# A selective scan: a separate ring for the raw delta, exponentials for two steps per instruction, and another order of waits before each product

### What is the reference?

```python
def step(h, inp):
    u_i, d_i, b_i, c_i = inp
    dA = jnp.exp(d_i[..., None] * A)
    h = h * dA + (d_i * u_i)[..., None] * b_i[:, None, :]
    y = jnp.einsum('gdn,gn->gd', h, c_i)
    return (h, y)
```

### Which lines change?

The raw delta gets a ring `delta` of its own, of the size of `decay` (4 slots of 1024 fp32 per partition). The DMA of a slot of it waits only until GpSimd has scaled the slot's block before; GpSimd reads `delta` and writes `decay`, and now it is GpSimd that waits until VectorE has done with the slot of `decay`. ScalarE takes the exponential of two steps (256 columns) in one instruction, after the copies of every second step. VectorE waits for it every second step only, and each product waits first for TensorE and last for ScalarE's copy; the last wait is the one that sits on the instruction.

```diff
-Y_STEPS=(5,7,9,11)
+Y_STEPS=(5,7,9,11); EXP_PART=2
...
-        decay=sb("decay",[128,RING,BLK*DH])
+        delta=sb("delta",[128,RING,BLK*DH]); decay=sb("decay",[128,RING,BLK*DH])
...
-                    wait(sp, decayed[-1], at(i,first,STEPS,(q-RING+1)*BLK))
-                    sp.dma_start(decay[:,q,:], delta_d[:, :, bass.ds((i*STEPS+q*BLK)*DH,BLK*DH)]).then_inc(delta_in[q],16)
+                    wait(sp, scaled, at(i,first,RING,q-RING+1))
+                    sp.dma_start(delta[:,q,:], delta_d[:, :, bass.ds((i*STEPS+q*BLK)*DH,BLK*DH)]).then_inc(delta_in[q],16)
...
-                    d=decay[:,q,:].rearrange("p (t d) -> p t d",d=DH)
+                    def steps(x): return x[:,q,:].rearrange("p (t d) -> p t d",d=DH)
+                    wait(pool, decayed[-1], at(i,first,STEPS,(q-RING+1)*BLK))
                     pool.wait_ge(delta_in[q], i*16+16)
-                    pool.tensor_tensor(d,d,neg_a[:,:].unsqueeze(1).broadcast_to((128,BLK,DH)),ALU.mult).then_inc(scaled,1)
+                    pool.tensor_tensor(steps(decay),steps(delta),neg_a[:,:].unsqueeze(1).broadcast_to((128,BLK,DH)),ALU.mult).then_inc(scaled,1)
...
-                d=decay[:,q%RING,t*DH:(t+1)*DH]
+                d=decay[:,q%RING,t*DH:(t+EXP_PART)*DH]
...
-                    if not (first is None and q==RING-1): exps(i,q+1,t)
-            for t in range(BLK): exps(0,0,t)
+                    if t%EXP_PART==EXP_PART-1 and not (first is None and q==RING-1): exps(i,q+1,t-EXP_PART+1)
+            for t in range(0,BLK,EXP_PART): exps(0,0,t)
...
-                        if c==0: dve.wait_ge(decay_ready, i*STEPS+s+1)
+                        if s%EXP_PART==0 and c==0: dve.wait_ge(decay_ready, i*(STEPS//EXP_PART)+s//EXP_PART+1)
+                        dve.wait_ge(added[c], i*STEPS+s+2)
                         wait(dve, copied[c], at(i,first,STEPS,s-1))
-                        dve.wait_ge(added[c], i*STEPS+s+2)
```

### What did one profiled run look like?

One profiled execution on the slowest core, in us unless ns is written; L12 is line 12 of the kernel. 1 busy time (PEld: TensorE's weight loads), 2 busy tenths in 40 slices (PEclk: granted clock), 3 DMA queues, 4 the chain that ended last, 5 costly groups with the idle time before them and its releaser, 6 DMA issues. The chain is left out here.

```text
span 7766.9 us, 257252 instructions
## 1 busy us (share of the span) xinstructions
PE 6301.9 (81%) x83510; PEld 3167.4 (41%) x83510; DVE 5995.9 (77%) x17280; ACT 4924.6 (63%) x17762; POOL 3413.1 (44%) x2161
## 2 busy tenths in 40 slices
PE   6787867888888888888888888887657898988888
PEld 3443434444444444444444444443543333333444
DVE  6767767888888888988888888887555655656776
ACT  3444534999999999999999999997112333332000
POOL 1311304555555555555555555554543222222555
PEclk7566575999999999999999999998778999999888
DMA  3433526666666666666666666666992000000000
GB/s 82 162 110 117 155 76 195 136 132 133 138 137 136 133 133 132 140 134 135 135 132 132 133 134 134 135 134 141 260 247 75 17 11 14 13 15 20 28 27 26
DMA packets 708072, 869.62 MB, mean 112 GB/s; under 512 B 149648, under 2 KB 583712, under 8 KB 682528
## 3 DMA queue, kind: packets, MB, share of 16 engines
q1 hardware_dynamic: 690464, 850.66, 47.3%
q10 hardware_dynamic: 17408, 16.78, 0.6%
HBM read 615.58 MB, written 251.66 MB: 112 GB/s over the span
## 5 line engine op out<-in xcount | busy, mean ns | idle before, releaser
L203 DVE TENSOR_TENSOR ss_state<-ss_decay,ss_state 128x172 f32<-128x172 f32 (+1 forms) x12288 | 3453.7, 337 | 471.7 <-ACT ss_hcopy L164 176.4
L239 PE MATMUL ss_state<-ss_drive,ss_bdiag 128*32 128x172 bf16 (+1 forms) x49152 | 2903.2, 254 | 647.1 <-DVE ss_state L203 454.4
L164 ACT ACTIVATE ss_hcopy<-ss_state 128x172 f32<-128x172 f32 x12285 | 3291.2, 312 | 96.3 <-DVE ss_state L203 63.4
L239 PEld LDWEIGHTS ss_state<-ss_drive,ss_bdiag 128*32 128x32 bf16 x49152 | 1305.4, 95 | 2357.2 <-DVE ss_state L203 1671.4
L145 POOL TENSOR_TENSOR ss_decay<-ss_decay,ss_neg_a 128x1024 f32<-128x1024 f32 x512 | 1211.3, 2366 | 1787.7 <-DMA ss_decay<-scratch_delta 1787.7
L227 PE MATMUL ss_y<-ss_hcopy,ss_cdiag 128*32 128x172 f32 (+1 forms) x24576 | 1507.5, 323 | 0.0
L159 ACT ACTIVATE ss_decay<-ss_decay 128x128 f32<-128x128 f32 x4096 | 1238.2, 302 | 178.4 <-POOL ss_decay L145 177.3
L132 POOL TENSOR_TENSOR ss_bdiag<-ss_bstream,ss_bmask 48x1024 bf16<-48x1024 bf16 x512 | 967.1, 1889 | 0.0
L378 POOL TENSOR_TENSOR pc_du<-pc_du,pc_dp 128x1024 f32<-128x1024 f32 x128 | 293.1, 2291 | 1028.9 <-ACT pc_dp L432 1028.9
L227 PEld LDWEIGHTS ss_y<-ss_hcopy,ss_cdiag 128*32 128x32 f32 x24576 | 614.2, 112 | 25.5 <-issue 2.7
L877 POOL TENSOR_TENSOR at_ev<-at_v,at_er 128x1024 f32<-128x1024 f32 x128 | 241.5, 1897 | 626.0 <-DVE at_er L933 309.4
(11 more groups left out here) (185 smaller groups left out, 6972.6 us busy)
## 6 DMA issues: line engine op xcount, KB each, us to landing
ss_decay<-scratch_delta SPq DMA_DIRECT2D x512, 512.0 KB, 8.9
scratch_drive<-pc_dp SPq DMA_DIRECT2D x128, 768.0 KB, 3.8
ss_drive<-scratch_drive SPq DMA_DIRECT2D x512, 192.0 KB
ss_drive<-scratch_drive SPq DMA_DIRECT2D x512, 128.0 KB
scratch_y<-ss_ysb SPq DMA_DIRECT2D x1024, 64.0 KB
ss_drive<-scratch_drive SPq DMA_DIRECT2D x512, 64.0 KB
md_ys<-scratch_y SPq DMA_DIRECT2D x128, 256.0 KB, 4.3
md_ys<-scratch_y SPq DMA_DIRECT2D x256, 128.0 KB, 3.9
```

Of the source, the lines that this page charges most:

```text
L164: act.activation(flat(hcopy[:,c,(s-1)%HRING,:],c),flat(state[c][(s-1)%2],c),ACT.Copy).then_inc(copied[c],1)
L203: op=dve.tensor_tensor(split(state[c][s%2],c),a,split(state[c][(s-1)%2],c),ALU.mult)
L239: op=pe.matmul(split(state[c][s%2][rows,:],c),bdiag[:,q,t].rearrange("p n g -> p (n g)")[:,rows],of_chunk(drive[:,q,t*DIRS*DH:(t+1)*DIRS*D ...
```

### What were the times without the change?

| what | value |
|---|---|
| time, median of 3 runs | 7759.19 us (7746.94 to 7771.52) |
| profiled execution, own time / span | 7768.67 us / 7766.9 us |
| busy share of the whole span: PE, DVE, ACT, POOL | 81%, 77%, 63%, 44% |
| stretch 3000 to 4000 us, inside the scan: busy us of 1000 of PE, DVE, ACT, POOL | 843.98, 886.73, 937.22, 557.65 |
| the same stretch: granted TensorE clock, DMA share, GB/s | 0.95, 0.64, 135 |
| products (three to a step) in the stretch 2500 to 3500 us | 3037 |
| waits of VectorE in the stretch 2500 to 3500 us: for ACT's copy, for PE | 47.1 us (42 times), 15.5 us (55 times) |

### What was expected?

It took ScalarE (937 of 1000 us busy) and VectorE (887) as near their limit, plus a stop per body. A step of 0.915 us in place of 0.988 saved 300 us, 290 taken: 7470 us, range 7370 to 7600.

### Faster or slower?

The kernel needs nearly the same time, 0.38% more.

| | median | runs |
|---|---|---|
| before | 7756.67 us | 7746.94 to 7771.81, 12 runs |
| after | 7791.24 us | 7781.70 to 7805.99, 12 runs |

The ratio of after to before is 1.0038, with a 95% interval of 1.0030 to 1.0047: 35 us slower, where 290 us less were forecast. The profiled execution of after has a span of 7781.3 us.

What follows compares the result with a forecast made beforehand.

Steps and rivals of the forecast that it cites:

- First term: Scan, once per 32-step body: delta in its own ring loads about a block earlier, ScalarE's stop goes, worth about 176 us.
- Second term: Scan between stops: paired exponentials free ScalarE by 0.1 us a step, VectorE becomes the limit, step 0.988 to near 0.915 us.
- The sum: Whole scan: at a step near 0.915 us, 4096 steps are 300 us shorter, of which 290 us are taken.
- The six products in 1.70 us: VectorE right after a stop: read as 0.273 us a product, the lower of two paces (0.273 to 0.294 us).
- The way to the other side: VectorE's products: TensorE wait off the instruction adds 20 ns to each of 12288, 250 us; about 7830 us; slower 4%.
- The waits on TensorE that were feared: Scan: TensorE, busy over 90% of the shorter step, may turn part of the ScalarE saving into waits for it.

### Why was the prediction wrong?

**The main cause.** The scan is held by a loop that the change does not touch. The queue of the sync engine loads the B terms of a body of 32 steps into a single buffer, so it waits until GpSimd has made its last B columns of the body before; the delta loads stand behind that wait in the same in-order queue; GpSimd's scaling waits for these loads, and its last B columns come after its scaling. About once per body this holds up ScalarE's exponential too, and with it VectorE (the stop). One turn took 31.61 us before and 31.78 us after, 128 times. With a second buffer for the B terms, and the queue's and GpSimd's loops written over pairs of bodies for it, the changed kernel took 7429 us in place of 7791, and the kernel before 7509 in place of 7757. That is the cause of the missing gain, shown by itself: while the loop is closed, what ScalarE saves comes back as a longer wait.

**First term, the stop goes and gives 176 us: wrong.** The prediction read the stop correctly up to the DMA of delta (ScalarE waits for GpSimd, GpSimd for the DMA), and then assumed that the DMA was late because its slot in the ring was still in use. It did not ask the queue. The queue waited for the slot only 46.5 us in 3600, and 1486 us for GpSimd at the B load ahead of it. The step that failed is "with a ring of its own, delta can be loaded about a block earlier". With the whole change the loads of the first three blocks were issued at the same time after the B load as before, to within 0.01 us, and that of the fourth 1.2 us earlier, where a block lasts 8 us. The wait for the slot itself moved to GpSimd, which waited 60 us in 1000 for VectorE. With the ring alone the kernel took 7777 us, where the kernel before took 7765, and ScalarE still waited 172 us for GpSimd; with two B buffers and no ring that wait fell to 15 us.

**Second term, ScalarE is freed by 0.1 us a step, VectorE becomes the limit and a step falls to about 0.915 us: not on the path, and mis-sized.** The price of a paired exponential was forecast as 405 ns and measured as 409, and the pace between the stops did become 0.89 us a step. But the mean step is the period of the loop over 32, and the loop has no work of ScalarE in it. Faster engines reach the stop sooner and wait longer: ScalarE's wait for GpSimd grew from 177 to 262 us. With the loop opened by the second B buffer the term appears: the paired exponentials and the order of waits, without the ring, bring 7509 us down to 7420, 89 us; with the ring alone it stays at 7513. That is 0.02 us a step, not 0.1. The 0.1 is a difference of durations, and the instructions overlap: from start to start two single exponentials take 0.44 us and a paired one 0.31, which frees 0.07 us a step, and the copies, 0.246 us each in place of 0.233, take 0.04 of it back. Why the copies take longer is open. Nor did VectorE become the limit: with the loop open and paired exponentials ScalarE was busy 972 of 1000 us and VectorE 947, and VectorE waited 17 us in 1000 for ScalarE's copy.

**The sum.** Its 290 us hold the first term too, because the mean step of 0.988 us contains the stop. The middle of 0.87 and 0.93 us is 0.90, which would make 360 us, not 300. The six products in 1.70 us, read as "right after a stop", stand 14 us behind the last one, where ScalarE went on at 2988.13 us; behind the stop at 3020 us five products followed at (1.46 - 0.337)/4 = 0.281 us. That 7470 us lies near what the kernel takes with the loop open (7429) is in part luck: opening the loop was worth about 250 us to the kernel before, where 176 were read for the stop, and the change then brought 80 more (7509 to 7429), 89 without its ring.

**The way to the other side, 20 ns more for each product by the order of waits: not what happened.** No run shows the 20 ns. The products between the stops followed each other at 0.279 us after the change, inside the 0.273 to 0.294 us of before, and with the loop open the kernel with the new order is the faster one. The waits on TensorE that were feared hardly came: VectorE waited 21 us for it in 1000, against 16.

**The 35 us that it became slower.** Their cause stays open. In one profiled execution of each kernel the mean period of the loop is 0.17 us longer after, and all of it before the fourth block's scaling starts (27.22 and 27.39 us after the B load), in the part in which GpSimd waits for the DMA of delta; but each mean is uncertain by about 0.1 us. The ring alone gave a ratio of 1.0012 and 31.63 us a body, the exponentials and the order of waits without the ring 1.0014 and 31.70, the whole 1.0038 and 31.78, where the kernel before has 31.61. A reason, such as the fourth block's delta being issued 1.2 us earlier into busy DMA engines (14.83 against 16.06 us after the B load), was argued only.

**How the profile showed it in advance.** A stop that comes once per loop body and not once per block points to something that exists once per body; the ring of delta has four slots, the B buffer one. The Trainium skill, "Perfetto Trace Analysis", Optimization Strategy, says that the same gap repeating on the engine that should be full can mean that there is no room to allocate the next tile, and names the number of buffers. This case agrees: with one buffer more ScalarE's wait of 262 us became 13. But the buffer that was short was not the one that the waiting engine reads.

### What carries over to other kernels?

When an engine waits for a DMA, ask next what the issuing queue was waiting for before it issued that DMA: in an in-order queue it may be a load of something else, for a buffer of something else. When a stop comes once per period, look for the loop of waits that closes once per period and add its parts; work outside that loop can get faster without moving the time, and its gain then shows up as a longer wait. A cheaper instruction that brings nothing should be tried again once such a loop is open: here the paired exponentials with the new order of waits made the kernel 0.14% slower while the loop was closed and brought 89 us once it was open. And what a cheaper instruction frees is read from start to start, not from durations, where instructions overlap.

### What did the runs show of the hardware that was not expected?

The granted TensorE clock fell where the scan stopped. In the stretch 3000 to 4000 us it is 0.95 of full speed before and 0.93 after the change, and 1.00 in the same stretch of all four kernels with two B buffers, which have no stop and where the engine is busy 887 to 899 us of 1000. By windows of after it was 1.00 from 3010 to 3016 us, 0.79 in the six us that hold the stop, in which the engine is busy 3.61 us, and 0.93 in the six us behind:

```profile
3010.00:3016.00 6.00, 5.34 (x120) 2.66 (x120) 5.81 (x24) 5.80 (x23) 0.53 (x1) 1.00 0.77 162
3016.00:3022.00 6.00, 3.61 (x72) 2.02 (x76) 3.33 (x13) 3.77 (x15) 3.67 (x2) 0.79 0.90 202
```

A mean of 0.79 is a mixture of the two levels, 2.4 and 1.2 GHz: the clock fell for part of that stretch, in which TensorE stood still for a while, and VectorE's waits for TensorE of 0.22 us (at 3020.66) and 0.37 us (at 3022.16) come right behind this stop. So a stop may cost a little more than its own length; no run here measured this part by itself.
